# Four landing waits per tile on GpSimd's gathers, in a kernel of deformable convolution, attention and experts

## The chip, the cores and the metric

The kernel runs on one core of one Trainium2 chip. The metric is the device time of one execution in microseconds (us), as the median of several runs. The kernel is written engine by engine: TensorE (PE), VectorE (DVE), ScalarE (ACT), GpSimd (POOL) and SyncE (SP) each have an instruction stream of their own, and they meet only through semaphores.

## The reference, cut to what matters

A picture batch `x` of 8 x 56 x 56 tokens with 128 channels goes through a deformable convolution with two normed residuals, then causal attention and a mixture of 8 experts. Only the first part bears on the change:

```python
xp = x @ w_in + b_in                                   # projected image, 4 groups of 32 channels
h = gelu(batch_norm(depthwise_conv(x)))
offset = (h @ w_off + b_off).reshape(N, H, W, 4, 9, 2)
mask = softmax((h @ w_msk + b_msk).reshape(N, H, W, 4, 9), axis=-1)
# for each token, group and kernel point: the bilinear sample of xp at a shifted place,
# four corners read with an index computed from the offsets
y = einsum('nghwpc,nhwgp->nhwgc', samples, mask) @ w_out + b_out
x = x + gamma1 * layer_norm(y)
m = gelu(x @ w_fc1 + b_fc1) @ w_fc2 + b_fc2
x = x + gamma2 * layer_norm(m)
# then attention over each picture's 3136 tokens and a top-2 mixture of experts, each with a residual
```

A token has 4 x 9 = 36 samples (GP), each of four corners with 32 channels.

## The kernel before

**Tiles.** The 25088 tokens are cut into 196 tiles of 128 tokens, one token to a partition. Of a token's 36 samples three (DENSE) are computed without any gather, with matmuls against weights made from distances. The other 33 (FETCHED) are gathered from a table in device memory (`column_table`), which holds the projected image so that one read of 512 bytes gives all four corners of a sample. A gather is one indirect transfer issued by GpSimd: for one sample number e it reads 128 rows, one to a partition, with the indices of column e of `idx_r`, 64 KB in all. A tile takes 33 of them.

**The ring.** The gathered corners go into `ring`, which has four slots (RING). SP loads a tile's indices and weights into `idx_r` and `wts_r` (`iw_in` counts the landings) as soon as DVE has freed the slot (`ring_free`). GpSimd waits for `iw_in` (L720), marks the tile begun (L721), issues the tile's 33 gathers (L723), each of which adds 16 to the semaphore `gathered[r]` of its slot when it has landed, and reports the tile through `tile_ready`. ScalarE copies the tile's weights to PSUM. DVE multiplies the ring's slot by them in place (L1080, `multiply`) and sums the products (L1092 and L1096, `sum_up`); then it frees the slot.

**The report of a tile, before.** After the sixth gather of a tile (e == 5) GpSimd waits until all 33 gathers of the tile before have landed, and only then adds 1 to `tile_ready` (L734). The first such report of the run stands for no tile, so DVE waits for t + 2. The last tile has its own wait and report behind the loop (L742). GpSimd's gathers stand in a loop with four tiles in its body (L739), run 49 times in three stretches that differ in how much of the table may be read.

**The other work.** A program written out by hand (`timeline`) gives every other engine the same order: in a slot, seven tiles with their projections and the MLP, woven with two pieces of attention and experts for older tokens and with two pieces of the first stage for pictures ahead. The attention of a later piece of a picture is longer, so tiles are taken in bursts. GpSimd does nothing but gathers once the constants are loaded.

Of the kernel before, what the change touches and what calls it, by code (L numbers as in the profile page):

```python
# [34 lines left out]
PRIMED = 16  # L35
RING = 4
# [12 lines left out]
MAGIC = 1597463007.0  # L49
DENSE = 3  # L50
FETCHED = GP - DENSE
DY = 4
VALID = DY - 1
NB = (POS + 2 * VALID - 1) // (2 * VALID)
STRIPES = (POS + VALID - 1) // VALID
APART = 2.5
ROWS_KEPT = 2 + DY
STAGES = NB // 2
# [29 lines left out]
def per_parity(j):  # L88

    return (NJ + 1) // 2 if j % 2 == 0 else NJ // 2  # L90


def build(nc, x, w, consts, out):
    N = x.shape[0]
    NTOK = N * TOK
    TILES = NTOK // 128
# [14 lines left out]
    def sb(name, shape, dt=F32):  # L111
        return ctx.enter_context(nc.sbuf_tensor(name, shape, dt))

    def sem(name):
        return ctx.enter_context(nc.semaphore(name))

    with ctx:
# [41 lines left out]
        w_out4 = sb("w_out4", [128, C])  # L159
        stripes = sb("stripes", [2 * PAD, NB, DY * CG])  # L160
        drow = sb("drow", [TT, LEAD, DENSE, NT, ROWS_KEPT])
# [7 lines left out]

        ring = sb("ring", [128, RING, FETCHED * CORNERS, CG])  # L170
        x0 = ring[0:TT].rearrange("p r e c -> p (r e c)")[:, 0:NJ * NT * C]\
# [57 lines left out]

        wts_p = bank[WTS_BANK][:, 0:FETCHED * CORNERS]  # L230
        zeros = kT[0:PAD, 0, 0:2 * C]
# [6 lines left out]
        iw_out = [sem(f"iw_out{i}") for i in range(2)]  # L238
        iw_in = sem("iw_in")
        passed = sem("passed")  # L240
        table_zeroed = sem("table_zeroed")
        x0_in = [sem(f"x0_in{j}") for j in range(NJ)]
        ident_in = sem("ident_in")
# [5 lines left out]
        gathered = [sem(f"gathered{i}") for i in range(RING)]  # L249
# [26 lines left out]
        tile_ready = sem("tile_ready")  # L276
# [82 lines left out]
        def zero_borders(eng, n, count):  # L359

            for y0, below in ((0, 0), (POS - 1, 1)):
                eng.dma_start(table_v[n, y0, :, 1:1 + IMG, below].rearrange("g x d -> x g d"),
                              zeros[0:IMG, 0:G * CG].rearrange("p (g d) -> p g d", g=G)).then_inc(count, 16)
            for x_ in (0, PAD - 1):
                eng.dma_start(table_v[n, :, :, x_].rearrange("y g b d -> y g (b d)"),
                              zeros[0:POS, :].rearrange("p (g d) -> p g d", g=G)).then_inc(count, 16)
# [314 lines left out]
        @block.gpsimd  # L681
        def _(pool):
            def const(dst, src):
                pool.dma_start(dst, src).then_inc(cst_in, 16)
                NCONST[0] += 1

            pool.memset(zeros, 0.0).then_inc(zeroed, 1)
            pool.wait_ge(zeroed, 1)
            pool.dma_start(gidx[:, :], consts["gidx"]).then_inc(gathered[RING - 1], 16)
            zero_borders(pool, 0, border_out)  # L690
            with nc.allow_non_contiguous_dma("constants"):
                const(w_out[:, :], w["w_out"])
                const(w_fc1[:, :], w["w_fc1"])
                const(w_fc2[:, :, :], w["w_fc2"].rearrange("(m p) c -> p m c", p=C))
                const(b_fc1[:, :], w["b_fc1"].rearrange("(m p) -> p m", p=C))
                for k, (g_, a_, c_) in enumerate((("gamma1", "ln1_g", "ln1_b"), ("gamma2", "ln2_g", "ln2_b"))):
                    const(gamma[:, k, :], w[g_].partition_broadcast(128))
                    const(ln_a[:, k, :], w[a_].partition_broadcast(128))
                    const(ln_c[:, k, :], w[c_].partition_broadcast(128))
                const(wqT, w["WqT"])  # L700
                const(wkT, w["WkT"])
                const(wv[:, 0:C], w["Wv"])
                const(wv_row, w["Wv"][0].partition_broadcast(C))
                const(w_rt[:, :], w["router_w"])
                const(w_ex[:, :, :], w["expert_w"].rearrange("e d c -> d e c"))
                const(b_ex[:, :], w["expert_b"])
                const(causal[:, :], consts["causal"])
                const(b_rt[:, :], w["router_b"].partition_broadcast(TT))
                const(dcol[:, :], consts["dense"])
                const(w_out4[:, :], w["w_out4"])  # L710
            for n in range(1, TABLES):
                zero_borders(pool, n, table_zeroed)
            pool.wait_ge(border_out, 16 * BORDERS)
            for par in range(2):
                pool.wait_ge(table_out[par], STORES * per_parity(par))

            def fill_ring(q, source):
                for r in range(RING):

                    pool.wait_ge(iw_in, q * (RING * 32) + (r + 1) * 32)  # L720
                    pool.sem_inc(tile_begun, 1)  # L721
                    for e in range(FETCHED):
                        pool.indirect_dma_start(  # L723
                            ring[:, r, e * CORNERS:(e + 1) * CORNERS, :].rearrange("p s c -> p (s c)"), None,
                            source, bass.IndirectOffsetOnAxis(ap=idx_r[:, r, e:e + 1], axis=0),
                        ).then_inc(gathered[r], 16)
                        if e == 5:


                            if r:  # L730
                                pool.wait_ge(gathered[r - 1], q * (16 * FETCHED) + 16 * FETCHED)
                            else:
                                pool.wait_ge(gathered[RING - 1], q * (16 * FETCHED) + PRIMED)
                            pool.sem_inc(tile_ready, 1)  # L734


            ends = [(n + 1) * TOK // 128 // RING for n in range(TABLES - 1)] + [TILES // RING]
            for n in range(TABLES):
                with pool.Fori(ends[n - 1] if n else 0, ends[n]) as q:  # L739
                    fill_ring(q, table[0:(n + 1) * POS * G * PAD])  # L740
            pool.wait_ge(gathered[RING - 1], 16 * FETCHED * (TILES // RING) + PRIMED)
            pool.sem_inc(tile_ready, 1)  # L742


        @block.scalar
        def _(act):
# [37 lines left out]
            def mlp(s, n, half, last, fronts, n_att, between, then):  # L784
                k0, k1 = PARTS[half]
                cols_ = (k1 - k0) * 128
                if last or not n_att:
                    turned_tile(s * BLK + k1 - 1)
                act.wait_ge(x1_turned, FIRST + s * 2 + half + 1)
                act.activation(x1T[:, 0:cols_], bank[half][:, 0:cols_], ACT.Copy).then_inc(x1T_kept, 1)  # L790

                act.wait_ge(fc2_made, FIRST + s * 2 + half)
                for c in range(NH):
                    act.wait_ge(fc1_made, FIRST + s * (2 * NH) + half * NH + c + 1)
                    act.activation(hid[:, c, 0:cols_], bank[FC1_BANKS[c % 2]][:, 0:cols_], ACT.Gelu,
                                   bias=b_fc1[:, c:c + 1]).then_inc(hid_kept, 1)
                if between:
                    p, _, k = between
                    keep_weights(p, n, k + 1)
# [25 lines left out]
            def widen_weights(gd, d):  # L825

                act.wait_ge(d_placed, FIRST + gd * DENSE + 1)
                act.activation(t1[:, :, :].rearrange("p t (r c) -> p t r c", r=DY),
                               drow[:, gd % LEAD, d, :, 2:].unsqueeze(3).broadcast_to([TT, NT, DY, CG]), ACT.Copy)                    .then_inc(d_weights_wide, 1)

# [141 lines left out]
        def _(dve):  # L972
# [97 lines left out]
            def multiply(p, n, k):  # L1070

                t = p * PAIR_TILES + n * BLK + k
                r = t % RING

                dve.wait_ge(tile_ready, t + 2)

                dve.wait_ge(y_turned, FIRST + t - (1 if k % BLK else 0))
                dve.wait_ge(wts_kept, FIRST + t + 1)
                corners = ring[:, bass.ds(r, 1)].rearrange("p o e c -> p (o e) c")
                dve.tensor_tensor(  # L1080
                    corners, corners, wts_p.unsqueeze(2).broadcast_to([128, FETCHED * CORNERS, CG]), ALU.mult)\
                    .then_inc(weighted, 1)
# [20 lines left out]
            def tile(p, n, k):  # L1103
                multiply(p, n, k)
                sum_up(p, n, k)
# [85 lines left out]
            def attention(i, j, h, s, fronts, first, second, now, ahead):  # L1191
# [3 lines left out]
                if first:  # L1195

                    multiply(*first)
# [143 lines left out]
            def dense_rows(i, j):  # L1341
# [17 lines left out]
                step.wait()  # L1359
                for dy in range(DY):  # L1360
                    step.did(dve.tensor_scalar(rows[:, :, :, 2 + dy], inside, float(dy), None, ALU.subtract))
# [108 lines left out]
        def _(pe):  # L1470
# [113 lines left out]
            def attention(i, j, h, s, fronts, first, second, now, ahead):  # L1584
                g = i * NJ + j
                u0 = units(i, j, 0)
                if now:
                    di, _, gd = dense_chunk(*now)
# [274 lines left out]
```

## Time and profile before

| | |
|---|---|
| time, median of 3 runs | 8409.59 us (8403.55 to 8414.04) |
| profiled execution's own time | 8418.78 us |
| its span, first to last instruction | 8417.0 us |
| mean granted TensorE clock | 0.879 of full speed |
| busy: TensorE matmul, weight load | 6638.4 us (79%), 3741.0 us (44%) |
| busy: VectorE, ScalarE, GpSimd | 5281.1 us (63%), 3596.5 us (43%), 6175.5 us (73%) |
| gather transfers | 426.82 MB, 18.1% of the 16 DMA engines' time |

The span is that of the profiled execution; the few microseconds between it and that execution's own time lie before the first and after the last instruction. A busy share counts an engine's own instructions; register, branch, semaphore and DMA-issuing instructions are not counted. In the profile's lists POOLq, DVEq and so on are the engines' sequencers, which execute those. "issue" is time in which an engine waited for nothing that the profile shows.

### The profile page before, as it was taken

To read this page: it belongs to the slowest core of one execution; us is meant where nothing else is said; L and a number is where in the kernel's file an instruction comes from. 1 tells how busy PE (TensorE), PEld (TensorE's weight loads), DVE (VectorE), ACT (ScalarE), POOL (GpSimd) and SP (SyncE) were. 2 spreads that over 40 slices of the span, in tenths; PEclk is the share of its full clock that TensorE was granted. 3 is DMA by queue.
4 is the path that set the end of the run, shared out by engine and by line. 5 is a ranking of instruction groups with operands and counts; after the bars stand their busy time and mean duration, and the time that the engine had idled before them with its cause. 6 is when DMAs were issued, how large, how long until landed. Compare 5 with 4: busy or idle time off the path is not lost.

```text
span 8417.0 us, 82620 instructions
## 1 busy us (share of the span) xinstructions
PE 6638.4 (79%) x24978; PEld 3741.0 (44%) x24978; DVE 5281.1 (63%) x11405; ACT 3596.5 (43%) x6964; POOL 6175.5 (73%) x6507
## 2 busy tenths in 40 slices
PE   5678788878877788878888778887888787878677
PEld 3344444444444444444444444444444444444334
DVE  5676566756576655766567656675666765566553
ACT  3444344534444344534435443444434443445332
POOL 6777777777777777777777777777777777777760
PEclk8789899988999899988998888998899898988788
DMA  4222222222222222222222222222222222222210
GB/s 105 67 71 67 73 67 66 71 67 73 65 72 66 69 71 64 74 70 64 70 70 69 71 62 71 71 72 67 64 74 66 71 65 67 59 64 59 64 50 5
DMA packets 670424, 562.89 MB, mean 67 GB/s; under 512 B 389530, under 2 KB 565890, under 8 KB 670032
## 3 DMA queue, kind: packets, MB, share of 16 engines
q0 software_dynamic: 208656, 426.82, 18.1%
q1 hardware_dynamic: 460704, 130.97, 7.0%
q8 instruction: 201, 3.29, 0.2%
q14 instruction: 191, 1.56, 0.1%
q10 hardware_dynamic: 672, 0.24, 0.0%
HBM read 487.56 MB, written 69.97 MB: 66 GB/s over the span
## 4 chain that ended last, share of the span: by engine, by line
POOL 49%; issue 18%; PE 17%; DVE 10%; ACT 3%; DMA 2%; SPq 0%; POOLq 0%; DVEq 0%; another core or an unknown queue 0%; ACTq 0%
POOL ring L723 49%; PE bank L1518 3%; PE bank L1613 3%; DVE ring L1080 3%; PE bank L1651 2%; PE bank L1637 2%; DMA ring<-column_table,idx_r 2%; DVE y L1092 2%; PE bank L1794 1%; PE bank L1773 1%; ACT arena L809 1%; ACT arena L812 1%; PE bank L1579 1%; PE bank L1574 0%; SPq L527 0%
## 5 line engine op out<-in xcount | busy, mean ns | idle before, releaser
L723 POOL DMA_INDIRECT ring<-column_table,idx_r x6468 | 6151.4, 951 | 1998.7 <-issue 1939.9
L1518 PE MATMUL bank<-arena,stripes 116*128 116x448 f32 (+1 forms) x3360 | 1517.7, 579 | 234.7 <-ACT arena L812 234.5
L1092 DVE TENSOR_REDUCE y<-ring 128x96 f32<-128x3456 f32 x196 | 1195.2, 6098 | 17.8 <-remote 14.9
L1080 DVE TENSOR_TENSOR ring<-ring,bank 128x4224 f32<-128x4224 f32 x196 | 892.1, 4552 | 314.3 <-POOLq L734 299.1
L1518 PEld LDWEIGHTS bank<-arena,stripes 116*128 116x128 f32 (+1 forms) x3360 | 617.9, 199 | 943.5 <-issue 530.4
L812 ACT ACTIVATE arena<-arena,dcol 116x896 f32<-116x896 f32 x840 | 875.2, 1042 | 27.4
L809 ACT ACTIVATE arena<-places,dcol 116x448 f32<-116x448 f32 x1120 | 681.1, 656 | 426.4 <-DVE places L1168 417.4
L1651 PE MATMUL bank<-pT,xh 112*128 112x448 f32 (+3 forms) x1792 | 783.5, 519 | 0.8
L1637 PE MATMUL bank<-qT,kT 128*112 128x448 f32 (+3 forms) x1792 | 756.8, 507 | 6.0 <-ACT qT L867 1.2
L1613 PE MATMUL bank<-kT,qT 128*112 128x448 f32 (+3 forms) x1792 | 723.7, 546 | 45.8 <-ACT qT L855 35.5
L873 ACT ACTIVATE pT<-bank 112x448 f32<-112x448 f32 (+3 forms) x896 | 449.5, 502 | 589.8 <-PE bank L1637 419.8
L1239 DVE RECIPROCAL rinv<-bank 112x2 f32<-112x2 f32 x112 | 18.6, 167 | 1044.7 <-PE bank L1665 1043.9
L1219 DVE TENSOR_REDUCE cmax<-bank 112x1 f32<-112x448 f32 (+3 forms) x896 | 505.6, 579 | 265.7 <-PE bank L1613 163.0
L961 ACT ACTIVATE arena<-bank,gate 112x128 f32<-112x128 f32 x1792 | 483.4, 373 | 394.5 <-DVE gate L1412 173.4
L1773 PE MATMUL bank<-w_ex,xnT 128*112 128x512 f32 x896 | 539.2, 732 | 30.0 <-ACT arena L961 30.0
L1176 DVE TENSOR_TENSOR part<-bank,part 128x448 f32<-128x448 f32 x168 | 104.2, 620 | 726.5 <-PE bank L1518 685.8
L1613 PEld LDWEIGHTS bank<-kT,qT 128*112 128x112 f32 x1792 | 324.3, 191 | 423.0 <-issue 275.8
L1637 PEld LDWEIGHTS bank<-qT,kT 128*112 128x112 f32 x1792 | 312.9, 177 | 335.1 <-issue 306.1
L1718 PE MATMUL bank<-xpad,diag 128*128 128x448 f32 x1008 | 413.7, 566 | 61.0 <-ACT xflat L898 46.9
L1794 PE MATMUL bank<-arena,ident 112*112 112x128 f32 x3584 | 457.0, 282 | 0.0
L1651 PEld LDWEIGHTS bank<-pT,xh 112*128 112x128 f32 x1792 | 313.4, 193 | 269.4 <-issue 219.3
L1794 PEld LDWEIGHTS bank<-arena,ident 112*112 112x112 f32 x3584 | 411.3, 180 | 30.3 <-issue 1.9
(192 smaller groups left out, 8042.3 us busy)
## 6 DMA issues: line engine op xcount, KB each, us to landing
ring<-column_table,idx_r POOLq DMA_INDIRECT x6468
column_table<-proj SPq DMA_DIRECT2D x196, 112.0 KB
corner_weight<-wts_s SPq DMA_DIRECT2D x56, 252.0 KB, 3.3
wts_r<-corner_weight SPq DMA_DIRECT2D x196, 72.0 KB
tin<-tokens SPq DMA_DIRECT2D x56, 224.0 KB, 3.1
out<-xn SPq DMA_DIRECT2D x56, 224.0 KB, 2.6
xin<-in_x SPq DMA_DIRECT2D x49, 224.0 KB
x<-in_x SPq DMA_DIRECT2D x28, 256.0 KB, 3.3
```

The costliest lines, as they stand in the source:

```text
L723: pool.indirect_dma_start(ring[:, r, e * CORNERS:(e + 1) * CORNERS, :].rearrange("p s c -> p (s c)"), None, source, bass.IndirectOffsetOnA ...
L809: act.activation(pair[:, k * CH:(k + 1) * CH], place[d], ACT.Abs, bias=dcol[0:2 * PAD, 2 * stage + k:2 * stage + k + 1]).then_inc(d_distan ...
L812: act.activation(pair, pair, ACT.Relu, bias=dcol[0:2 * PAD, NB:NB + 1], scale=-1.0)\
L1080: dve.tensor_tensor(corners, corners, wts_p.unsqueeze(2).broadcast_to([128, FETCHED * CORNERS, CG]), ALU.mult)\
L1092: step.did(dve.tensor_reduce(y[:, k % BLK % 2, 0:(G - 1) * CG].rearrange("p (g c) -> p g c", c=CG), terms[:, 0:whole].rearrange("p (g e) c ...
L1219: dve.tensor_reduce(cmax[:, q, c:c + 1], bank[S_BANKS[m % 3]][0:TT, 0:keys(j, c, q)], AX.X, ALU.max).then_inc(s_read, 1)
L1518: pe.matmul(bank[SUM_BANKS[d]][:, 0:CH], stripes[0:rows, k, :], hats2[item % HAT_PAIRS][0:rows, k % 2 * CH:(k % 2 + 1) * CH], start=(k == ...
L1613: ins = pe.matmul(scores[0:TT, 0:n], qT[:, q * TT:(q + 1) * TT], kT[:, c, 0:n], start=True, stop=(c < j))
L1637: ins = pe.matmul(scores[0:TT, q0:CH], kT[:, c, t * TT:(t + 1) * TT], qT[:, q0:CH], start=True, stop=(c < j))
L1651: pe.matmul(bank[1][:, q0:CH], xh[:, b, :], pT[:, b % 2, q0:CH], start=(b == 0), stop=(b == blocks(j) - 1)).then_inc(px_made, 1)
L1773: pe.matmul(bank[EXPERT_BANKS[m % 3]][0:TT, :], xnT[:, m // 2 * TT:(m // 2 + 1) * TT], w_ex[:, 4 * (m % 2):4 * (m % 2) + 4, :], start=True ...
L1794: ins = pe.matmul(total, ident[0:TT, 0:TT], picked[:, t % 2, e], start=False, stop=(e == NE - 1))
```

## The change

A tile's 33 gathers are issued in four groups of 9, 8, 8 and 8. After each group GpSimd waits until all gathers of this tile so far have landed (`landed` gives the count, with the 16 that the last slot's semaphore holds from the start) and adds 1 to a new semaphore, `pool_passed`, that nobody waits for. After the last group it reports the tile at once, so DVE waits for t + 1. The wait after the sixth gather and the one behind the loop are gone. The diff:

```diff
+GROUP_ENDS = (9, 17, 25, FETCHED)
...
+        pool_passed = sem("pool_passed")
...
+            def landed(r, count):
+
+                return 16 * count + (PRIMED if r == RING - 1 else 0)
+
             def fill_ring(q, source):
                 for r in range(RING):
...
                         ).then_inc(gathered[r], 16)
-                        if e == 5:
-
-
-                            if r:
-                                pool.wait_ge(gathered[r - 1], q * (16 * FETCHED) + 16 * FETCHED)
-                            else:
-                                pool.wait_ge(gathered[RING - 1], q * (16 * FETCHED) + PRIMED)
-                            pool.sem_inc(tile_ready, 1)
+                        if e + 1 in GROUP_ENDS:
+                            pool.wait_ge(gathered[r], q * (16 * FETCHED) + landed(r, e + 1))
+                            pool.sem_inc(pool_passed, 1)
+                    pool.sem_inc(tile_ready, 1)
...
-            pool.wait_ge(gathered[RING - 1], 16 * FETCHED * (TILES // RING) + PRIMED)
-            pool.sem_inc(tile_ready, 1)
...
-                dve.wait_ge(tile_ready, t + 2)
+                dve.wait_ge(tile_ready, t + 1)
```

## Rows read from the trace of the kernel before

**Rows 1.** The page: the chain that ended last, and the costliest group.

```profile
POOL 49%; issue 18%; PE 17%; DVE 10%; ACT 3%; DMA 2%; SPq 0%; POOLq 0%; DVEq 0%; another core or an unknown queue 0%; ACTq 0%
...
L723 POOL DMA_INDIRECT ring<-column_table,idx_r x6468 | 6151.4, 951 | 1998.7 <-issue 1939.9
```

**Rows 2.** Who waited for whom on GpSimd: total us, times, longest us.

```profile
POOL ring L723 <- issue: 1939.9, 6367, 0.3
POOL ring L723 <- DMA wts_r<-corner_weight: 32.3, 14, 28.3
POOL ring L723 <- DMA ring<-column_table,idx_r: 26.5, 87, 0.3
```

**Rows 3.** The gather's line by itself: ns min/median/max, first and last start us.

```profile
L723 POOL DMA_INDIRECT ring<-column_table,idx_r x6468: 940/945/1445, 53.3 to 8174.1; - x196
```

**Rows 4.** Timeline of GpSimd over a tile's seam: start us, us, [idle before <-releaser].

```profile
4074.80 0.94 POOL L723 DMA_INDIRECT ring<-column_table,idx_r  x1 [0.30 <-issue]
4076.05 0.94 POOL L723 DMA_INDIRECT ring<-column_table,idx_r  x1 [0.30 <-issue]
4077.30 0.95 POOL L723 DMA_INDIRECT ring<-column_table,idx_r  x1 [0.30 <-issue]
4078.55 0.94 POOL L723 DMA_INDIRECT ring<-column_table,idx_r  x1 [0.30 <-DMA ring<-column_table,idx_r]
```

**Rows 5.** Lines of GpSimd's sequencer: ns min/median/max, first and last start us.

```profile
L721 POOLq EVENT_SEMAPHORE  x196: 17/17/17, 52.4 to 8118.3; - x196
...
L734 POOLq EVENT_SEMAPHORE  x196: 17/17/17, 55.4 to 8134.8; - x196
...
L742 POOLq EVENT_SEMAPHORE  x1: 17/17/17, 8176.7 to 8176.7; - x1
...
L739 POOLq COMPARE_BRANCH  x49: 40/53/53, 205.8 to 8160.1; - x49
```

**Rows 6.** Chain of waits, 4000 to 4200 us, its landings: start us, us, what.

```profile
4032.99 2.41 DMA ring<-column_table,idx_r
...
4074.80 3.58 DMA ring<-column_table,idx_r
...
4116.15 2.37 DMA ring<-column_table,idx_r
...
4157.91 2.47 DMA ring<-column_table,idx_r
```

**Rows 7.** Chain of waits, 50 to 64 us: around the first gathers.

```profile
50.17 2.23 DMA wts_r<-corner_weight
...
52.42 0.02 POOLq L721
52.44 0.83 issue
...
55.40 0.02 POOLq L734
```

**Rows 8.** Timeline of GpSimd, 0 to 60 us: first transfer, first gathers.

```profile
0.75 0.30 POOL L687 MEMSET kT<- 58x256 f32 x1 [0.29 <-POOLq L1843]
1.37 0.71 POOL L689 DMA_DIRECT2D gidx<-in_const_gidx  x1 [0.32 <-POOL kT L687]
...
53.27 1.04 POOL L723 DMA_INDIRECT ring<-column_table,idx_r  x1 [28.34 <-DMA wts_r<-corner_weight]
54.61 0.99 POOL L723 DMA_INDIRECT ring<-column_table,idx_r  x1 [0.30 <-issue]
```

**Rows 9.** DVE's product: the line in 7840 to 8270 us, and two timeline rows.

```profile
L1080 DVE TENSOR_TENSOR ring<-ring,bank x9: 4544/4553/4555, 7845.8 to 8263.6; 128x4224 f32<-128x4224 f32 x9
...
7845.77 4.55 DVE L1080 TENSOR_TENSOR ring<-ring,bank 128x4224 f32<-128x4224 f32 x1 [22.17 <-POOLq L734]
...
8263.62 4.55 DVE L1080 TENSOR_TENSOR ring<-ring,bank 128x4224 f32<-128x4224 f32 x1 [0.35 <-remote]
```

## The prediction

> **What bounds the kernel now.** I read the chain of waits first, since it says which engine the end hangs on: GpSimd's gathers and the issue time between them hold two thirds of it [rows 1]. TensorE has the larger busy share in the table above, so the chain had to be checked against GpSimd itself. There the reader is to see three numbers: 6468 gathers, 951 ns each in the mean, and 1939.9 us of "issue" before 6367 of them, 0.30 us apiece [rows 1, 2]. That makes 1.25 us from one gather's start to the next, and the line by itself confirms it over the whole run: from 53.3 to 8174.1 us, 8120.8 us for 6467 steps, 1.256 us each, 41.4 us for a tile of 33 [rows 3]. The only stop worth the name is the 28.3 us before the very first gather [rows 2]. GpSimd's stream of gathers is therefore the bound from 53 to 8174 us, without a gap, and whatever is put between two gathers is paid in full unless something hides it.
>
> **What hides the wait that is there now.** The old code also waits for landings, once a tile, after the sixth gather of the next tile. The timeline shows gathers 0.30 us apart straight through the stretch in which such a wait ended, the one put down to a landing no later than the others [rows 4]. The reason is that GpSimd's sequencer, which executes the waits, runs ahead of the engine. The last tile's begin (L721) is passed at 8118.3 us, while the last gather starts at 8174.1 [rows 3, 5]: 55.8 us, or 44.5 gathers of 1.256 us, of which 33 are the tile's own, so it stands 11 to 12 gathers ahead. Its landing wait (L734) is passed at 8134.8, 39.3 us or 31.3 gathers before the last start: the engine is then in the tile's second gather, and about four more of the six lie queued. Those cover the stop.
>
> **What the change removes.** The old waits cost the engine nothing beyond the usual 0.30 us (26.5 us over 87 cases, [rows 2]), so taking them away gives back nothing. That DVE now waits for a count of t+1 instead of t+2 only renumbers: a tile is reported at the landing of its last gather, before as after. ScalarE, TensorE and SP are not edited.
>
> **What it adds.** Four waits a tile, 784 in all, 783 of them with a gather behind them. Each waits for the landing of the gather issued just before it, so nothing is left in the queue that could cover it, however deep the queue is. Queued behind the waiting sequencer stand the next group's gathers, and for them DVE's product of that tile (L1080). The price of one wait has two parts.
>
> First, the landing. The chain gives it from the start of a tile's last gather to the sequencer's release: 2.41, 3.58, 2.37 and 2.47 us in one stretch, mean 2.71, median 2.44 [rows 6]. The very last gather, with nothing behind it as in the new code, starts at 8174.1 and its wait is passed at 8176.7 (L742): 2.6 us [rows 3, 5]. I take 2.6; the bounds are 2.44 and 2.71.
>
> Second, the restart, which the run shows only once for a gather on an idle engine: the sequencer passes L721 at 52.42 us, released by the load of the weights, and the first gather starts at 53.27, 0.85 us later [rows 7, 8]. That this is not a cold start alone follows from the next row: L734 is passed at 55.40 after six more dispatches, 2.98 us or 0.49 each, an ordinary price for handing over such an instruction, and 0.85 is one of these and the usual 0.30 [rows 7]. The other bound is GpSimd's first plain transfer, which starts 0.32 us after the end of the memset it waits for (0.75 + 0.30 = 1.05, start 1.37, [rows 8]); it is another instruction, so I take 0.85.
>
> From the last gather's start to the next group's first start it is then 2.6 + 0.85 = 3.45 us where it was 1.256: 2.19 us more for each of 783 waits, **1718 us**. The Trainium skill, "DMA: Bandwidth & Descriptors", section "Anatomy of one DMA — SWDGE (gpsimd) path", states about 2.0 us fixed plus the bytes over 436e3 for one such transfer; 64 KB would make an estimate of 2.15 us. Put in place of 2.6 it would give 1.74 us a wait and 9770 us in the end, inside my range; the rows above, 2.37 at the least, stand higher and are used.
>
> **Seams between tiles.** The sequencer's second increment, the wait for the next indices, and at every fourth tile the loop's branch were executed ahead and cost the engine nothing; behind a true wait they lie on its path. The rows give 17 ns for an increment or wait and 53 ns for the branch, without the gaps between them [rows 5]. I take 0.2 us a tile, **39 us**, between 0 and 78.
>
> **What comes back at the end.** DVE took the last tile at 8263.62 us, 86.9 us after it was ready at 8176.7, because the other work of the last slots kept it busy [rows 5, 9]. The last tile that it had to wait for was eight tiles earlier, at 7845.77 [rows 9]. So its own work for eight tiles is 417.9 us. In the new kernel eight tiles take GpSimd 8 x (41.4 + 4 x 2.19 + 0.2) = 403 us, and DVE reaches the last tile only 15 us after it is ready: **72 us** of the tail return. What follows that product, 8263.6 to 8417, stays. Nothing else returns, since DVE and TensorE merely wait longer for tiles.
>
> **The sum**, against the profiled execution's own 8418.8 us: + 1718 + 39 - 72 = 10,104 us. The profiled execution is 9 us above the median of the runs, so 10,095 us is forecast for the median.
>
> **The rivals.**
> Shorter restart: the idle engine begins 0.32 us after the landing, as the memset's follower did [rows 8]. A wait then costs 2.6 + 0.32 - 1.256 = 1.66 us, 1303 us in all; eight tiles take 386 us, the tail gives 55 back: 9,700 us. With the 2.44 us landing and free seams it is 9,540. Against it stands the 0.85 us row, which is the same instruction in the same place.
> Longer restart: the first gathers on the idle engine took 1.04 and 0.99 us instead of 0.945 [rows 3, 8]. If every group pays that (0.14), and landings are 2.71 us, a wait costs 2.44 us; with 78 us of seams and 82 back it is 10,320 us. For it: the idle engine is what the change makes 783 times. Against: that was the first use of the instruction in the run.
> No change: the waits are absorbed as the old ones are, 8,410 us. It needs gathers queued behind the awaited one, and the sequencer cannot have sent any [rows 5]. It would also come out if the awaited counts were already reached when the sequencer gets there.
> Faster: a gather is slow because the transfers before it are still under way, and after a drained group it is cheap. The waits cost 4 x 2.19 = 8.8 us a tile, so it decides from 0.27 us off each of 33 gathers, 0.951 to 0.685 us; at 0.60 the tile would gain 2.8 us and the run would take about 7,870 us. Against: the least of all 6468 is 0.940, and the first ones, with no gather ahead of them, took longer, not less [rows 3, 8].
>
> **How the numbers follow.** The forecast gets 77%; its own range, with 2.44 to 2.71 us for a landing, is 9,970 to 10,180 us. The shorter restart gets 10%, the longer one 8%, no change 2%, faster 3%. The range reaches over both restarts, 9,690 to 10,330 us, and leaves out the two cases without a slowdown and the outermost bound of the short one. What a measurement here can tell from no change is about 0.2%, 17 us. Faster 3%, same 2%, slower 95%.
>
> **What would show it.** In the changed profile the gather's mean stays near 951 ns, and the idle time before it grows from 2.0 to about 3.7 ms, some 1.7 ms of it named as landings of the ring; the timeline shows 8 or 9 gathers 0.30 us apart, then a gap of 2.5 us. The gather line runs from 53 to some 9,930 us, and DVE's last product starts within 30 us of the last landing. I am wrong in the first part if the gaps stay 0.30, in the restart if they are near 2.0, in the tail if the last product is still 80 us late. The whole prediction falls if some gathers are much shorter than 0.94 us.

## The result and the profile after

The changed kernel takes 10,073.91 us (median of 8 runs, 10,056.38 to 10,085.72), the kernel before 8409.45 us in the same runs: 1.198 times as long, 95% interval 1.1966 to 1.1992. Forecast were 10,095 us and a range of 9,690 to 10,330.

The page of the changed kernel, its chain and two of its costliest groups; the gather is L729 now:

```profile
POOL 50%; issue 24%; DMA 20%; PE 4%; DVE 1%; ACT 0%; SPq 0%; POOLq 0%; DVEq 0%; another core or an unknown queue 0%; ACTq 0%
...
L729 POOL DMA_INDIRECT ring<-column_table,idx_r x6468 | 6145.1, 950 | 3736.8 <-issue 2267.7
L1080 DVE TENSOR_TENSOR ring<-ring,bank 128x4224 f32<-128x4224 f32 x196 | 892.4, 4553 | 2191.8 <-POOLq L736 2181.0
```

Beside [rows 1] two things have moved. The landings of the ring, 2% of the chain before, are 20% of it, and TensorE and DVE have all but left it: almost the whole run now hangs on GpSimd. The gather itself is the same (950 ns), while the idle time before it went from 1998.7 to 3736.8 us, 1738.1 more, which divided by the 783 waits that a gather follows is 2.22 us each. DVE pays for nothing here; it waits 2181 us for reports (L736) because the tiles come later.

Who waited for whom on GpSimd, total us, times and longest us, beside [rows 2]:

```profile
POOL ring L729 <- issue: 2267.7, 5881, 4.5
POOL ring L729 <- DMA ring<-column_table,idx_r: 1439.9, 586, 5.5
POOL ring L729 <- DMA wts_r<-corner_weight: 29.2, 1, 29.2
```

A landing that used to release a gather after 0.30 us now does so after 2.46 in the mean (1439.9 over 586). The other 197 waits are in the first row: "issue" never lasted over 0.3 us before and goes up to 4.5 here. In the trace 195 of them are the seams, all that the run has: there the sequencer passes the report and the next tile's begin after the landing, and the profile no longer puts the wait down to the landing. The landing is on record all the same (the last one in the chain below), so the row's name must not be read as idle time without a cause.

The chain of waits from 3078 to 3130 us shows one wait after the other, start us, us, what:

```profile
3083.86 3.67 DMA ring<-column_table,idx_r
3087.53 0.02 issue
3087.55 0.02 POOLq L735
3087.57 0.73 issue
3088.30 0.94 POOL ring L729
3089.24 0.30 issue
...
3097.05 2.52 DMA ring<-column_table,idx_r
...
3109.55 2.63 DMA ring<-column_table,idx_r
...
3121.69 2.57 DMA ring<-column_table,idx_r
3124.26 0.02 issue
3124.28 0.02 POOLq L735
3124.30 0.06 issue
3124.36 0.02 POOLq L736
3124.38 0.06 issue
3124.44 0.03 POOLq L726
3124.47 0.04 issue
3124.52 0.02 POOLq L727
3124.53 0.73 issue
3125.27 0.94 POOL ring L729
```

Each group ends in a landing of 2.5 to 2.6 us from its last gather's start, now and then 3.7, then a restart: 0.77 us from the landing to the next gather, of which 0.73 pass after the sequencer has let go (L735). Behind the group's first gather the old 0.30 us return at once. The last group is a tile's end, where the report (L736) and the next tile's begin (L726, L727) stand in line as well: 1.01 us instead of 0.77, so this seam costs 0.24; over all 195 seams it is 0.31 in the mean.

The lines one by one, ns min/median/max, first and last start us, beside [rows 3, 5, 9]:

```profile
L729 POOL DMA_INDIRECT ring<-column_table,idx_r x6468: 938/945/1507, 54.1 to 9905.8; - x196
...
L735 POOLq EVENT_SEMAPHORE  x784: 17/17/17, 69.3 to 9908.3; - x196
...
L736 POOLq EVENT_SEMAPHORE  x196: 17/17/17, 106.3 to 9908.4; - x196
...
L1080 DVE TENSOR_TENSOR ring<-ring,bank x196: 4544/4554/4556, 146.9 to 9919.1; 128x4224 f32<-128x4224 f32 x196
```

The last gather starts 1731.7 us later than before. But DVE takes the last tile 10.7 us after its report (9908.4 to 9919.1), where it was 86.9 us late before, so 76.2 us came back. With 3.1 us more behind that product (to the end of the span 156.5 against 153.4) the span grows by 1658.6 us, from 8417.0 to 10,075.6.

### The profile page after: what moved, and what is told of

Read it like the earlier page. It is cut to its first block, busy times and chain, and to the rows that moved or that the text cites. A ratio compares the mean times of both kernels' runs of the same rounds, so it can differ in the third digit from the quotient of the medians.

```text
span 10075.6 us, 83697 instructions
## 1 busy us (share of the span) xinstructions
PE 6747.7 (67%) x24978; PEld 3811.3 (38%) x24978; DVE 5272.3 (52%) x11405; ACT 3600.2 (36%) x6964; POOL 6169.2 (61%) x6507
## 4 chain that ended last, share of the span: by engine, by line
POOL 50%; issue 24%; DMA 20%; PE 4%; DVE 1%; ACT 0%; SPq 0%; POOLq 0%; DVEq 0%; another core or an unknown queue 0%; ACTq 0%
POOL ring L729 50%; DMA ring<-column_table,idx_r 20%; PE bank L1613 1%; PE bank L1651 1%; PE bank L1637 1%; PE bank L1518 0%; SPq L529 0%; PE bank L1773 0%; PE bank L1794 0%; DVE ring L1080 0%; PE bank L1574 0%; PE bank L1579 0%; POOLq L735 0%; DVE y L1092 0%; DMA tin<-tokens 0%
## 5 line engine op out<-in xcount | busy, mean ns | idle before, releaser
L729 POOL DMA_INDIRECT ring<-column_table,idx_r x6468 | 6145.1, 950 | 3736.8 <-issue 2267.7
L1690 PE MATMUL bank<-w_in,xflat 128*112 128x128 f32 x448 | 100.6, 397 | 971.3 <-DVE places L1168 939.6
L1613 PE MATMUL bank<-kT,qT 128*112 128x448 f32 (+3 forms) x1792 | 684.6, 522 | 46.5 <-ACT qT L855 35.5
L1718 PE MATMUL bank<-xpad,diag 128*128 128x448 f32 x1008 | 457.3, 614 | 127.4 <-issue 79.8
L1690 PEld LDWEIGHTS bank<-w_in,xflat 128*112 128x112 f32 x448 | 85.8, 272 | 1002.9 <-DVE places L1168 968.5
```

Source lines behind the costliest of these rows:

```text
L729: pool.indirect_dma_start(ring[:, r, e * CORNERS:(e + 1) * CORNERS, :].rearrange("p s c -> p (s c)"), None, source, bass.IndirectOffsetOnA ...
L1613: ins = pe.matmul(scores[0:TT, 0:n], qT[:, q * TT:(q + 1) * TT], kT[:, c, 0:n], start=True, stop=(c < j))
```

## The experiments

**One, two and three gathers behind the awaited one.** The theory was that a wait costs what its landing and the restart take, less the work that is queued behind it. The rival was that a wait costs the same wherever it stands. So the four waits stay, for the same four groups, but each is passed only after LAG further gathers have been issued; so that a count can't be met by a later gather, each group has its own semaphore. Based on the kernel before:

```diff
-                        ).then_inc(gathered[r], 16)
-                        if e == 5:
+                        ).then_inc(gathered[r][group(e)], 16)
+                        if e + 1 - LAG in GROUP_ENDS:
+                            k = group(e - LAG)
+                            pool.wait_ge(gathered[r][k], q * (16 * SIZES[k]) + 16 * SIZES[k])
+                            pool.sem_inc(pool_passed, 1)
+                        if e + 1 == LAG:      # the last group of the tile before, then its report
...
+                                pool.wait_ge(gathered[r - 1][3], q * (16 * SIZES[3]) + 16 * SIZES[3])
```

One behind:

> The same four waits a tile for the same four groups, but each is passed only after one more gather has been issued, which then lies queued behind the awaited landing; each group counts on a semaphore of its own. Theory of the drained queue: a wait costs landing plus restart less what is queued. In the changed kernel the 783 gaps average 2.52 us; one queued gather covers a step of 1.25, so 0.97 us beyond the usual 0.30 remain, 758 us in all, 32 come back at the end: 9,136 us. Rival (the waits cost the same wherever they stand, since each stops the sequencer until a landing): as the changed kernel, 10,074 us. Rival (only the restart is paid, 0.75 us a stop): about 9,000 us.

Two behind:

> Two gathers issued behind the awaited one before each wait. Drained queue: two steps cover 2.5 us, only the late landings show, 63 us by the gaps of the changed kernel: 8,470 us. Rival (each stop costs wherever it stands): 10,074 us. Rival (each stop costs its restart of 0.75 us whatever lies queued): about 9,000 us, as with one behind.

Three behind:

> Three gathers issued behind the awaited one before each wait. Drained queue: nothing is left but the rarest landings, 8 us: 8,418 us, not to be told from the kernel before. It also tells what the 784 waits and increments themselves cost with nothing to wait for: nothing. Rivals as with two behind: 10,074 or about 9,000 us.

Measured: 9112.17 us (ratio 1.0827, interval 1.0809 to 1.0845), 8475.85 us (1.0074, 1.0058 to 1.0091) and 8418.92 us (1.0007, 0.9997 to 1.0017). The page's gather group (L730 in these), with one, two and three behind, in that order:

```profile
L730 POOL DMA_INDIRECT ring<-column_table,idx_r x6468 | 6139.6, 949 | 2744.1 <-issue 1735.2
```

```profile
L730 POOL DMA_INDIRECT ring<-column_table,idx_r x6468 | 6148.1, 951 | 2062.5 <-issue 1904.0
```

```profile
L730 POOL DMA_INDIRECT ring<-column_table,idx_r x6468 | 6146.7, 950 | 2007.7 <-issue 1902.9
```

The idle time over that of the kernel before is 745, 64 and 9 us, against 758, 63 and 8 expected. Both rivals that the expectations name fall: the same number of waits for the same landings costs 1738, 745, 64 or 9 us by nothing but the gathers queued behind. With one behind, the chain of waits still shows the whole price, 2.46 us to the landing and 0.77 to the next start, 3.23 us together:

```profile
4015.05 2.46 DMA ring<-column_table,idx_r
4017.51 0.02 issue
4017.53 0.02 POOLq L737
4017.55 0.73 issue
4018.28 0.94 POOL ring L730
```

but beside the awaited gather's own 1.25 us another 1.25 are filled by the one gather that ran meanwhile, and GpSimd idles 1.04 us. With two behind, 2.5 us are filled besides its own, and only landings that come late still show:

```profile
POOL ring L730 <- DMA ring<-column_table,idx_r: 127.9, 234, 3.2
```

Of the 783 waits 70 leave a gap of more than 0.5 us there, with three behind 10. With three nothing shows that the runs could tell from the kernel before, so the waits and the increments as instructions cost nothing that can be seen.

**Eight groups.** Is the price one of the wait, or of the gathers that are drained?

```diff
-GROUP_ENDS = (9, 17, 25, FETCHED)
+GROUP_ENDS = (5, 9, 13, 17, 21, 25, 29, FETCHED)
```

> The changed kernel with eight groups of 5 and 4 instead of four. Drained queue, price by the wait: 7 waits inside a tile at 2.15 us and one at the seam at 2.42 (its gaps less 0.30), 196 x 7 x 2.15 + 195 x 2.42 = 3,420 us; the tiles then come slower than DVE's own work for them, so all of the 87 us of the tail return: 11,750 us. Rival (the price goes with the gathers drained, so that a small group lands sooner): a wait costs half and the time stays near 10,074 us.

Measured: 11,739.78 us (1.3960, 1.3936 to 1.3983). The page's gather group, then the last report and DVE's last product from the lines one by one:

```profile
L729 POOL DMA_INDIRECT ring<-column_table,idx_r x6468 | 6132.7, 948 | 5422.9 <-DMA ring<-column_table,idx_r 3356.8
```

```profile
L736 POOLq EVENT_SEMAPHORE  x196: 17/17/17, 119.1 to 11582.1; - x196
...
L1080 DVE TENSOR_TENSOR ring<-ring,bank x196: 4541/4554/4556, 146.5 to 11582.2; 128x4224 f32<-128x4224 f32 x196
```

3424 us more than before over 1567 waits are 2.19 us each: a group of four pays what a group of eight pays. DVE takes the last tile 0.1 us after its report, so the whole 86.9 us of lag are gone, as expected.

**One group.** The other way round, one wait a tile, for all 33:

```diff
-GROUP_ENDS = (9, 17, 25, FETCHED)
+GROUP_ENDS = (FETCHED,)
```

> The changed kernel with one group of 33: one drain a tile, at the seam, and the report right behind it. 195 x 2.42 = 471 us; eight tiles take 8 x 43.9 = 351 us of GpSimd against DVE's 418, so 20 us return: 8,863 us. Rival (a large group lands later, since more of it is under way): above 8,900 us. Rival (what costs is the count of waits inside a tile, not the drain at the seam, which was waited for in the kernel before too): 8,412 us.

Measured: 8872.44 us (1.0547, 1.0530 to 1.0565). The page's gather group and, line by line, the last report and the last product:

```profile
L729 POOL DMA_INDIRECT ring<-column_table,idx_r x6468 | 6143.6, 950 | 2486.6 <-issue 2440.7
```

```profile
L736 POOLq EVENT_SEMAPHORE  x196: 17/17/17, 98.0 to 8656.7; - x196
...
L1080 DVE TENSOR_TENSOR ring<-ring,bank x196: 4540/4554/4556, 148.2 to 8721.3; 128x4224 f32<-128x4224 f32 x196
```

488 us over 195 seams are 2.50 us each, a little over the 2.42 expected; the product is 64.6 us late, so 22 us return (20 expected). The rival of a large group that lands later gets little: the sequencer passes the wait 2.67 us after the start of the last gather in the mean, against 2.60 at the seams of the changed kernel. That the waits inside a tile are what costs (8,412 us) is refuted. The wait for a whole tile was there before, after the sixth gather of the next one, and cost nothing; moved to the seam, it costs 5.5% alone.

**The first 160 tiles, and the last 36.** These test the tail: if the 72 us return because DVE catches up in the last tiles, waits in the early tiles must return nothing and waits in the last 36 all of it. Both are the kernel before with the group waits added in some rounds of the loop, its report untouched:

```diff
+                        if paced and e + 1 in GROUP_ENDS:
+                            pool.wait_ge(gathered[r], q * (16 * FETCHED) + landed(r, e + 1))
+                            pool.sem_inc(pool_passed, 1)
                         if e == 5:
...
-            ends = [(n + 1) * TOK // 128 // RING for n in range(TABLES - 1)] + [TILES // RING]
+            ends = [(n + 1) * TOK // 128 // RING for n in range(TABLES - 1)] + [40, TILES // RING]
...
+                    fill_ring(q, table[0:min(n + 1, TABLES) * POS * G * PAD], n in PACED)   # (0, 1, 2), or (3,)
```

> The kernel before, with the four group waits of the change put into its first 160 tiles alone; the report of a tile stays where it was before. The changed kernel's gaps give 3 x 2.15 + 2.42 = 8.88 us a tile, 1,420 us. By the forecast's tail the last 36 tiles run as before and DVE is 87 us late at the end again, so nothing returns: 9,832 us. Rival (no tail returned; a tile's waits merely cost 1,664 / 196 = 8.5 us each net): 9,770 us.

> The same waits in the last 36 tiles alone. 36 x 8.88 = 320 us, and by the forecast's tail all of the 72 us return here, since eight slow tiles are enough for DVE to catch up: 8,660 us. Rival (8.5 us net for every tile alike): 8,718 us; with no return at all 8,732 us.

Measured: 9824.58 us (1.1683, 1.1663 to 1.1702) and 8652.86 us (1.0286, 1.0269 to 1.0304). The last report (L751) and DVE's last product (L1089) line by line, with the waits in the first 160 tiles:

```profile
L751 POOLq EVENT_SEMAPHORE  x1: 17/17/17, 9585.1 to 9585.1; - x1
...
L1089 DVE TENSOR_TENSOR ring<-ring,bank x196: 4546/4554/4557, 146.8 to 9666.0; 128x4224 f32<-128x4224 f32 x196
```

and in the last 36:

```profile
L751 POOLq EVENT_SEMAPHORE  x1: 17/17/17, 8478.0 to 8478.0; - x1
...
L1089 DVE TENSOR_TENSOR ring<-ring,bank x196: 4539/4554/4556, 147.3 to 8498.8; 128x4224 f32<-128x4224 f32 x196
```

The product is 80.9 us late in the one and 20.8 in the other, 86.9 before: 6 us return from the first 160 tiles, where the forecast was none, and 66 from the last 36. The times follow the tail (9,832 and 8,660 expected) and not an even price (9,770 and 8,718). The two add up to 1417.3 + 245.5 = 1662.8 us over the kernel before, the change itself to 1664.5.

## Why the prediction was right, step by step

**The bound and the cover.** GpSimd's gathers were the bound and stayed it. That the old wait was free because the sequencer stood 11 to 12 gathers ahead [rows 3, 5] is shown by the runs with one, two and three behind, and by one group alone: three gathers behind the awaited one are enough, none costs 2.2 to 2.5 us. The 11 to 12 were read from one tile; in the trace of the kernel before they hold at 191 of the 196 begins.

**The price of a wait and the seams.** Forecast 1718 + 39 = 1757 us, measured 1738. The parts were off in opposite directions, and that the sum came so near is in part their cancelling. The restart, 0.85 us from the run's one cold case [rows 7, 8], is 0.755 us in the mean of the 588 waits inside a tile, from the sequencer's pass (L735) to the next gather's start (0.02 and 0.73 in the chain shown): 74 us less. The prediction's support for 0.85 did not add up either, since 0.49 for handing over and the usual 0.30 make 0.79. The landing, 2.6 us from a gather's start to the sequencer's pass, is 2.64 in the mean of all 783 (median 2.52, late ones raise the mean): 31 us more. The seam, forecast 0.2 us, is 0.31 in the mean: 22 us more. Together that is some 20 us less.

**The estimate from the page.** The Trainium skill, "DMA: Bandwidth & Descriptors", section "Anatomy of one DMA — SWDGE (gpsimd) path", gave by its figures an estimate of 2.15 us for a landing and of 9770 us for the time (9757, if carried to the median as the forecast was). The trace does not agree: 2.5 us is the usual landing here, counted from the start of the gather's own 0.95 us, and 2.64 the mean. The same page's section "Rules for kernel authors" advises to issue a transfer early and to wait for it late; the trace agrees, and the runs here say how late: after two more gathers of 1.25 us for most landings, after three for all but a few.

**The tail.** Forecast 72 us back with DVE 15 us late; measured 76.2 and 10.7. It came about as forecast: the last product that had to wait for its report is again eight tiles before the last, at 9507.4 us, and from there GpSimd took 401.0 us for the eight tiles and DVE 411.7 (403 and 417.9 forecast).

**The sum.** 10,104 us against the profiled execution's 10,077.48, 27 us too high: 19 in the waits and seams, 6 in the gathers (6145.1 instead of 6151.4 us), 4 in the tail, less 3 behind the last product.

**The rivals.** The shorter restart (0.32 us) is refuted by 0.73 in the chain. The longer one was near with its landing (2.71 us, measured 2.64) and wrong in its slow first gathers: behind a gap the gather takes 0.945 us in the mean. No change needed gathers queued behind the wait, which is what the runs with two and three behind supply. Faster fell with the gather's 950 ns, unchanged on a drained queue, and with a least of 938 instead of 940.

**What the profile was to show.** All of it came but one: of some 1.7 ms to be named as landings only 1439.9 us are, since 197 waits, the 195 seams among them, stand under "issue".

No version that beats the kernel before came out of this: the bound is 33 gathers a tile at 1.25 us, and no placing of waits can make that less.

## What to carry to other kernels

Where one engine issues transfers back to back and is the bound, a wait of its sequencer is free as long as the engine has queued work left until the landing and the restart are through. Here that is 3.2 to 3.4 us from the start of the awaited gather: its own step of 1.25 us and two more gathers hide most of these waits (64 us are left of 1738), and a third one hides the late landings too (9 us). The same wait for the last one issued costs the full gap each time: 2.19 us in groups of four, 2.22 in groups of eight, 2.50 in groups of 33, where a seam stands behind each. Before pricing such a wait, look in the trace how far the sequencer runs ahead of its engine, and after it, whether the consumers were late at the end, since a slower producer gives that part back.

## What was not expected of the hardware

TensorE's granted clock, a mean over stretches at its two levels of 1.2 and 2.4 GHz, went down together with its busy share, though nothing of its work was changed. It was 0.879 of full speed over the run with TensorE busy 79%, 0.816 with 67% in the changed kernel, and 0.772 with 58% with eight groups; the same 24,978 matmuls were busy for 6638, 6748 and 6823 us. The runs with waits in one part of the tiles show it by stretches (us, PE, PEld, DVE, ACT, POOL busy, PEclk, DMA share, GB/s). With the waits in the last 36 tiles, a stretch without them and then one with them:

```profile
53.00:6600.00 6547.00, 5241.44 (x19805) 2948.34 (x19804) 4249.64 (x9219) 2872.31 (x5526) 4957.83 (x5215) 0.89 0.27 69
6900.00:8400.00 1500.00, 960.57 (x3553) 543.20 (x3551) 728.34 (x1489) 522.59 (x1029) 939.14 (x992) 0.79 0.19 52
```

With the waits in the first 160 tiles, a stretch with them and then one without them:

```profile
53.00:6825.00 6772.00, 4559.83 (x16924) 2575.11 (x16922) 3633.17 (x7904) 2458.90 (x4725) 4223.87 (x4445) 0.82 0.22 57
8400.00:9580.00 1180.00, 889.20 (x3266) 500.73 (x3267) 666.83 (x1335) 494.42 (x962) 892.72 (x943) 0.85 0.22 62
```

The late tiles have a lower clock than the early ones even without waits (0.85 against 0.89), so early must be compared with early and late with late: the waits go with 0.82 instead of 0.89 there and 0.79 instead of 0.85 here. Behind a bound on GpSimd no cost of this shows in the gathers. The 3.1 us more after the last product may come from it (0.80 against 0.82 in those stretches); no run isolates that.
